# Merged token and attention matrices in a vision-tower kernel: value bias on VectorE, key and query biases on ScalarE, position sum on GpSimd

**Profiler page.** How to read it: one execution, slowest core, us unless ns; L and a number is a source line. 1 busy time by engine, 2 the same in 40 slices (tenths; PEclk the granted TensorE clock), 3 DMA queues, 4 the chain that set the end, 5 groups by cost and what they waited for, 6 DMA issues and landing times. The chain is left out here.

```text
span 1381.2 us, 33034 instructions
## 1 busy us (share of the span) xinstructions
PE 1295.1 (94%) x8946; PEld 1188.9 (86%) x8947; DVE 1184.9 (86%) x3453; ACT 641.1 (46%) x1275; POOL 806.0 (58%) x811
## 2 busy tenths in 40 slices
PE   7799999999999999999999996889999989999995
PEld 6688888888888888888888886889999989999994
DVE  3589999998999989989999898988888878888885
ACT  2122323213223232132231325768877778888882
POOL 1235666656656667566665664655555546665565
PEclk9899999999999999999999999999999999999998
DMA  8501221211212112112121125889999878778872
GB/s 299 180 32 48 73 71 55 88 47 64 79 47 80 63 60 83 47 72 71 52 87 52 63 78 193 282 292 324 334 322 320 297 242 253 249 236 245 246 242 97
DMA packets 84857, 209.34 MB, mean 152 GB/s; under 512 B 15872, under 2 KB 25376, under 8 KB 84256
## 3 DMA queue, kind: packets, MB, share of 16 engines
q1 hardware_dynamic: 58624, 135.20, 31.0%
q0 software_dynamic: 26176, 73.47, 14.1%
HBM read 97.42 MB, written 84.90 MB: 132 GB/s over the span
## 5 line engine op out<-in xcount | busy, mean ns | idle before, releaser
L1407 POOL DMA_INDIRECT records<-rec,place_of x256 | 267.3, 1044 | 130.0 <-issue 67.9
L1646 PE MATMUL pair<-x_hi,w_sb 128*128 128x256 f32 x1152 | 227.7, 290 | 9.3 <-DMA w_sb<-every 8.4
L1667 PE MATMUL pair<-every,g_hi 128*128 x1152 | 223.3, 287 | 9.0 <-DVE raw L1796 6.0
L785 ACT ACTIVATE kt_sb<-pair,key_scale 128x256 f32<-128x256 f32 x128 | 50.1, 474 | 377.0 <-PE pair L551 377.0
L1839 POOL DMA_INDIRECT partial<-raw,row_of x144 | 142.3, 988 | 110.0 <-DVE raw L1796 74.2
L1646 PEld LDWEIGHTS pair<-x_hi,w_sb 128*128 128x128 f32 x1152 | 186.9, 194 | 12.1 <-DMA w_sb<-every 5.4
L1839 POOL DMA_INDIRECT out<-raw,row_of x144 | 144.2, 1002 | 90.2 <-DVE raw L1796 46.0
L1667 PEld LDWEIGHTS pair<-every,g_hi 128*128 128x128 f32 x1152 | 186.9, 194 | 11.2 <-issue 11.0
L1667 PE MATMUL pair<-every,g_lo 128*128 x576 | 164.4, 285 | 0.0
L1646 PE MATMUL pair<-x_lo,w_sb 128*128 128x256 f32 x576 | 164.2, 285 | 0.0
L1709 ACT ACTIVATE pair<-pair,b_sb 128x256 f32<-128x256 f32 x288 | 118.7, 448 | 60.8 <-PE pair L1646 38.4
(11 more groups left out here) (205 smaller groups left out, 3262.6 us busy)
## 6 DMA issues: line engine op xcount, KB each, us to landing
x_in<-records SPq DMA_DIRECT2D x144, 272.0 KB
w_sb<-every SPq DMA_DIRECT2D x72, 512.0 KB
raw<-partial SPq DMA_DIRECT2D x72, 256.0 KB
x_sb<-x_fm SPq DMA_DIRECT2D x32, 512.0 KB, 3.6
records<-rec,place_of POOLq DMA_INDIRECT x258, 2.4
raw<-w SPq DMA_DIRECT2D x16, 256.0 KB, 5.0
records<-pads SPq DMA_DIRECT2D x2, 1904.0 KB
records<-pads SPq DMA_DIRECT2D x14, 272.0 KB
```

The lines of the kernel that those rows point to most:

```text
L1407: pool.indirect_dma_start(records, bass.IndirectOffsetOnAxis(ap=place_of[:, j, n, c:c + 1], axis=0), rec[:, j, c, :], None).then_inc(scatt ...
L1646: mm = pe.matmul(hidden(j)[:, f, rows], w[:, h, k, f * P:(f + 1) * P], x[:, o, k, rows], start=(n == 0), stop=(n == 3 * KC - 1))
L1667: mm = pe.matmul(dst, x[:, o, k, c * P:(c + 1) * P], w, start=(n == 0), stop=(n == 3 * KC - 1))
```

**Timings so far.**

| | before |
|---|---|
| Time, median of 3 runs | 1385.38 us (1381.33 to 1390.58) |
| Time of the profiled execution | 1383.03 us |
| Its span | 1381.2 us |
| PE busy | 1295.1 us (94%) |
| PE weight loads busy | 1188.9 us (86%) |
| VectorE (DVE) busy | 1184.9 us (86%) |
| ScalarE (ACT) busy | 641.1 us (46%) |
| GpSimd (POOL) busy | 806.0 us (58%) |

**Computes.**

```python
h = (patches(x) + pos_emb) @ dense_w + dense_b        # 16 x 1024 x 256
h = concat([cls_tok, h], axis=1)
a = layernorm(h)
q, k, v = rope(a @ W_Q), rope(a @ W_K), a @ W_V
h = h + (q @ k.T * decay_mask) @ v                    # gamma 0.96875
t = layernorm(h)
h = h + t + sum(combine[e] * (gelu(t @ w1[e] + b1[e]) @ w2[e] + b2[e]) for the 2 chosen e)
```

**Change tried.** The layer norm's mean is taken out of the projection's columns ahead of time, and the projection is multiplied into the key, query and value matrices once at the start (`merge`), so that keys, queries and values come straight from the split pixels. The projected block itself is still computed for the residual path. `transpose_a`, `split_a` and `low_a` go, and so do the position products at the start (`position`). GpSimd adds the positions to the pixels (`add_position`) before they are split, two turns ahead and between its rotation of the keys and that of the queries; the split pixels get two buffers. The merged matrices leave biases: ScalarE adds those of keys and queries in place in PSUM, and VectorE adds that of the values while it moves them to SBUF (`take_v`), which ScalarE did before without a bias (`copy_v`). The diff, cut to its core:

```diff
         x_sb = sb("x_sb", [P, KC, W])
-        x_hi = sb("pixels_hi", [P, KC, W], F32R)
-        x_lo = sb("pixels_lo", [P, KC, W], F32R)
+        x_hi, x_lo = [None, None], [None, None]
+        x_hi[0] = sb("pixels_hi0", [P, KC, W], F32R)
+        x_lo[0] = sb("pixels_lo0", [P, KC, W], F32R)
         dense_hi = sb("dense_hi", [P, KC, DX], F32R)
         dense_lo = sb("dense_lo", [P, KC, DX], F32R)
-        posw = sb("posw", [P, S // P, DX])
+        pos_sb = sb("pos_sb", [P, KC, S])
+        sb("pixels_end", [P, 64])
         qkv_hi = sb("qkv_hi", [P, QKV], F32R)
         qkv_lo = sb("qkv_lo", [P, QKV], F32R)
...
                         mm.then_inc(h0_mm, 1)
 
-            def transpose_a(i, j):
-
-                wait(pe, h1_done, 2 * both(i, j, -2))
-                pe.wait_ge(h0_done, 2 * own(i, j))
-                for k in range(KC):
-                    for c in range(TILES):
-                        mm = pe.transpose(pair[3][:, k, c * P:(c + 1) * P], h0[:, j, c, k * P:(k + 1) * P],
-                                          ident_sb[:, :])
-                    mm.then_inc(at_mm, 1)
-
             def features(i, j, m):
 
                 dst, done = ((pair[0], q_mm), (pair[1], k_mm))[m]
-                x = (lambda k: a_hi[:, k, :]), (lambda k: a_lo[:, k, :])
+                x = (lambda k: x_hi[j][:, k, :]), (lambda k: x_lo[j][:, k, :])
                 if m == 1:
 
                     wait(pe, z_done, states_through(i, j, -2) + 2 if lives(i, j, -1) else 0)
...
+            mm.then_inc(turned_mm, 1)
+
+            def merge(dst, weight):
+
+
+                for k in range(KC):
+                    for j in range(KC):
+                        mm = pe.matmul(dst(k), dense_t[:, j, k * P:(k + 1) * P], weight(j), start=(j == 0),
+                                       stop=(j == KC - 1))
+                mm.then_inc(merged_mm, 1)
+
+            merge(lambda k: pair[1][:, k, :], lambda j: query_key(qkv_sb)[:, :, j, :])
+            pe.wait_ge(turned_done, 2)
+            router_columns(pair[2][:, 1, 0:KC * E], value_t).then_inc(ext_mm, 1)
+            pe.wait_ge(cls_turned, 1)
...
-            def position(part, dst):
-                for c in range(TILES):
-                    at = (part * TILES + c) * P
-                    for k in range(KC):
-                        mm = pe.matmul(own_bank(*dst, c), pos_sb[:, k, at:at + P], dense_sb[:, k, :],
-                                       start=(k == 0), stop=(k == KC - 1))
-                mm.then_inc(posw_mm, 1)
...
                     scores(i, j)
-                if lives(i, j, 1):
-                    transpose_a(image(i, j, 1), parity(j, 1))
                 if lives(i, j, 0):
                     state_steps(i, j)
...
-                act.activation(x_hi[:, :, :], x_sb[:, :, :], ACT.Copy).then_inc(x_hi_done, 1)
-
-            def split_a(i, j):
-
-                wait(act, q_mm, 2 * own(i, j, -1))
-                copy_banks(lambda m: a_hi[:, m, :], pair[3], at_mm, 2 * both(i, j, -1), a_hi_done)
-
-            def copy_v(i, j):
-
-                wait(act, o_mm, 2 * own(i, j, -2))
-                for m, buf in enumerate((pair[2], pair[3])):
-                    act.wait_ge(v_mm, 2 * own(i, j, -1) + m + 1)
-                    act.activation(v_sb[j][:, 2 * m:2 * m + 2, :], buf[:, :, 0:DX], ACT.Copy).then_inc(v_done, 1)
+                act.wait_ge(x_summed, own(i, j))
+                wait(act, q_mm, 2 * own(i, j, -2))
+                act.activation(x_hi[j][:, :, :], x_sb[:, :, :], ACT.Copy).then_inc(x_hi_done, 1)
+
+            def add_bias(i, j, m):
+
+                src, mm = ((pair[1], k_mm), (pair[0], q_mm))[m]
+                for f in range(KC):
+                    act.wait_ge(mm, 2 * own(i, j, -1) + f + 1)
+                    act.activation(src[:, f, :], src[:, f, :], ACT.Identity, bias=qk_bias[:, 1 - m, f:f + 1])\
+                        .then_inc(biased, 1)
 
...
...
 
             def turn(i, j):
                 if lives(i, j, 0):
-                    copy_v(i, j)
+                    add_bias(i, j, 0)
+                    add_bias(i, j, 1)
                 if first_turn(i, j):
                     exps(1, 0)
...
                 if lives(i, j, 0):
                     copy_kt(i, j)
-                if lives(i, j, 1):
-                    split_a(image(i, j, 1), parity(j, 1))
                 if is_last(i, j, -1):
                     experts.high_x(act, 0, 1)
                 if lives(i, j, -1):
...
...
 
-            def add_position(i, j):
+            def take_v(i, j):
+
+                if first_turn(i, j):
+                    dve.wait_ge(bias_split, 1)
+                wait(dve, o_mm, 2 * own(i, j, -2))
+                for m, buf in enumerate((pair[2], pair[3])):
+                    dve.wait_ge(v_mm, 2 * own(i, j, -1) + m + 1)
+                    dve.tensor_tensor(v_sb[j][:, 2 * m:2 * m + 2, :], buf[:, :, 0:DX],
+                                      value_bias[:, :].unsqueeze(1).to_broadcast([P, 2, DX]), ALU.add).then_inc(v_done, 1)
+
+            def take_h0(i, j):
 
                 wait(dve, h1_done, 2 * both(i, j, -2))
                 for m, buf in enumerate((pair[0], pair[2])):
                     dve.wait_ge(h0_mm, 2 * own(i, j, -1) + m + 1)
-                    at = j * TILES + 2 * m
-                    dve.tensor_tensor(h0[:, j, 2 * m:2 * m + 2, :], buf[:, :, 0:DX], posw[:, at:at + 2, :], ALU.add)\
-                        .then_inc(h0_done, 1)
+                    dve.tensor_tensor(h0[:, j, 2 * m:2 * m + 2, :], buf[:, :, 0:DX],
+                                      bias_sb[:, :].unsqueeze(1).to_broadcast([P, 2, DX]), ALU.add).then_inc(h0_done, 1)
 
             def first_moments(i, j):
                 dve.wait_ge(h0_done, 2 * own(i, j))
...
             def low_x(i, j):
                 dve.wait_ge(x_hi_done, own(i, j))
 
-                wait(dve, h0_mm, 2 * own(i, j, -1))
-                dve.tensor_tensor(x_lo[:, :, :], x_sb[:, :, :], x_hi[:, :, :].bitcast(F32), ALU.subtract)\
+                wait(dve, q_mm, 2 * own(i, j, -2))
+                dve.tensor_tensor(x_lo[j][:, :, :], x_sb[:, :, :], x_hi[j][:, :, :].bitcast(F32), ALU.subtract)\
                     .then_inc(x_lo_done, 1)
 
-            def low_a(i, j):
-
-                wait(dve, q_mm, 2 * own(i, j, -1))
-                for m in range(2):
-                    dve.wait_ge(a_hi_done, 2 * both(i, j, -1) + m + 1)
-                    dve.tensor_tensor(a_lo[:, m, :], pair[3][:, m, :], a_hi[:, m, :].bitcast(F32), ALU.subtract)\
-                        .then_inc(a_lo_done, 1)
-
             def rotate(i, j, m):
 
 
-                src, mm, tables = ((pair[1], k_mm, 2), (pair[0], q_mm, 0))[m]
+                src, tables = ((pair[1], 2), (pair[0], 0))[m]
                 wait(dve, rope_done, 2 * own(i, j, -1) - 1 + m)
-                dve.wait_ge(mm, 2 * own(i, j))
+                dve.wait_ge(biased, 4 * own(i, j, -1) + 2 + 2 * m)
                 for dst, table in ((by_cos, tables), (by_sin, tables + 1)):
...
...
                     low_x(image(i, j, 1), parity(j, 1))
                 if lives(i, j, 0):
                     rotate(i, j, 0)
+                    take_v(i, j)
                 if lives(i, j, -2):
                     take_logits(both(i, j, -3))
...
                 if lives(i, j, -1):
                     after_retention(image(i, j, -1), parity(j, -1))
                 if lives(i, j, 1):
-                    add_position(image(i, j, 1), parity(j, 1))
+                    take_h0(image(i, j, 1), parity(j, 1))
                 if lives(i, j, -2):
                     take_ranks(both(i, j, -3))
...
                 if lives(i, j, 0):
                     states(i, j, state_tiles(j)[:2])
-                if lives(i, j, 1):
-                    low_a(image(i, j, 1), parity(j, 1))
                 if lives(i, j, 0):
                     states(i, j, state_tiles(j)[2:])
...
...
                 pool.tensor_tensor(dst[:, 0:tiles], var_eps[which][:, 0:tiles], half[:, 0:tiles], ALU.pow)\
                     .then_inc(rstd_done[which], 1)
 
+            def add_position(i, j):
+
+                pool.wait_ge(x_loaded, 16 * own(i, j))
+                pool.tensor_tensor(x_sb[:, :, :], x_sb[:, :, :], pos_sb[:, :, j * W:(j + 1) * W], ALU.add)\
+                    .then_inc(x_summed, 1)
+
             def rotate(i, j, m):
...
+
             def turn(i, j):
                 if lives(i, j, 0):
                     rotate(i, j, 0)
+                if lives(i, j, 2):
+                    add_position(image(i, j, 2), j)
                 if lives(i, j, 0):
                     rotate(i, j, 1)
                 if first_turn(i, j):
```

More of the change, by code:

```diff
@@ L268, in phase1 @@
         s0 = sb("s0", [P, 1])
+        dense_c, bias_c = by_cos[:, 0, :, D:2 * D], by_cos[:, 1, :, D:D + P]
+        a0_t = by_sin[:, 1, 1, 0:D].rearrange("p (k n) -> p k n", k=KC)
+        sums = sb("sums", [P, KC + 1])
+        qk_bias = sb("qk_bias", [P, 2, KC])
+        value_bias = sb("value_bias", [P, DX])
```

(184 more changed lines are left out.)

32 lines of the change are left out of this document (11 added, 21 removed).

**After the run.** The edit cost 6.4% of the run time.

The change made the kernel slower: 1473.76 us (1471.06 to 1480.15, 4 runs) for 1386.18 us before on the same chip, a ratio of 1.0639 with a 95% interval of 1.0586 to 1.0692.

The account below looks back on a forecast made before the run. The turn was taken as set not by PE alone but also by small VectorE steps held during GpSimd's operations, with query rotation and projection queued behind. 1385 + 63 (blocked turns) - 5 (start) = 1443 us, range 1385 to 1462.

Parts of the forecast that it names:

- this mechanism: In the turns, the router's remaining two-operand VectorE steps wait for GpSimd's 2.5 us position add, and the query rotation with them.
- The blocked time: Wait behind the position add: 2.25 of its 2.5 us counted per turn, 63 us over 28 turns.
- The start: Before the turns: shorter without position products and with merged matrices, giving back perhaps 5 us.
- The transposes: Eight fewer a turn on PE, 1.04 us; partly under a wait for ScalarE's key copy, so little leaves the path.
- The faster alternative: Router's small steps slip past the position add, PE's 1.04 us come off turns: about 1350 us; faster by over 1%: 0.16.
- the value bias on VectorE: In each turn, VectorE gets about 1.4 us of work back for adding the value bias.
- the biases on ScalarE: In the turns, ScalarE's new bias passes should end before VectorE wants the keys.
- VectorE's two passes: Two residual passes of the normed tokens leave VectorE each turn, written as 2 x 0.68 = 1.28 us.

**Why the prediction had the sign and the cause right and the size too small.**

Measured were 88 us more; 58 us had been forecast (1443 us), with a range that ended at 1462 us.

**The main cause.** GpSimd's position add of 2.35 us stands right behind its key rotation, where VectorE runs the router's small steps; these do not finish until it ends, and the query rotation and PE's projection queue behind them. With the add moved behind the query rotation and nothing else touched, the kernel took 1387.98 us, as before (1387.73 us). With nothing but such an add put into the kernel before, it took 1460.09 us. The forecast had named this mechanism, from a small router step, "hit", that ended with GpSimd's rotation steps in the profile before. It had named only steps with two operands in SBUF; "taken", a copy with a single one, was held as well (1075 ns on average for 194 before). The Trainium skill, "SBUF — State Buffer", section "SBUF: two separate sides", says that VectorE and GpSimd contend for one pair of SBUF ports as for an exclusive lock, and that the loser blocks until the holder's instruction is over. The trace agrees for the add: two four-column steps took 2.93 us and ended 0.03 us after it. It does not agree for a short power step of GpSimd, inside whose 1.09 us a VectorE step with two SBUF inputs took 0.23 us; there the measurement decides.

**The blocked time.** 2.25 us a turn had been put down for it, 63 us in 28 turns. With PE's clock held up by extra products the turn was 27.02 us for 25.01 us before, which leaves 2.01 us a turn, 56 us, for the blocked time. This term was right in kind and about 7 us high.

**The missing term.** The sum had no price for what PE's longer wait does to PE itself. In nine of fifteen turns the granted clock fell to 0.50 early in the projection behind that wait, as after 2.33 us of idleness at 477.40 us, and VectorE, which reads the projected block next, waited for it (8.4 us in 15 turns where it had not waited). With PE kept busy through the wait by 22 products that are thrown away, the turn was 0.89 us shorter on average and the kernel took 23 us less (1450.60 us). In 28 turns 0.89 us are 25 us. Before, waits of 0.6 to 0.9 us at the same place had left every projection at full pace. Why some of the longer waits bring the fall and others do not stays open: both kinds are 2.1 to 3.6 us long. The Trainium skill, "TensorE: Matmul & The Clock Gate", section "HAM oscillation — how this bites in real kernels", describes a wait, there for a DMA, ahead of each group of matmuls, from which each group starts at half clock. The trace agrees in part: the granted clock was 0.50 from 477.70 to 480.80 us and 1.00 on both sides, but it fell 0.3 us into the projection, and not in every turn.

**The start.** A gain of 5 us had been expected of it, from the position products that go. It lost 7.5 us: the first query rotation began at 64.32 us for 56.81 us, because GpSimd's add ahead of it waited for a load that landed at 62 us. That wait is only a part of it. With the add behind the query rotation the first rotation began at 57.22 us, but the second at 86.82 us for 81.00 us before, which is 5.8 us late (7.0 us in the changed kernel). In between, the add still held a small VectorE step until it ended, and PE ran at a granted clock of 0.77 for 1.00 before. What starts that slow stretch is not shown. The shorter start gave at most 1.6 us: PE's projection in the first turn began at 55.44 us in the changed kernel for 56.99 us before, and with the add moved only at 57.40 us.

Together 56 + 25 + 7.5 is 88.5 us, for 88 us measured; 25 and 12.5 us of it are the two steps that the forecast had missed: the clock, which its sum left out, and the start, 5 us of gain that were 7.5 us of loss.

**The transposes.** Little of PE's 1.04 us had been expected to come off the path. Hardly any did: with the add out of the way the turn was 24.91 us for 25.01 us. In that kernel PE waited for ScalarE's key copy (8.9 us in 16 turns, none before) and a little longer for the query rotation (14.3 us for 12.5 us) instead. The faster alternative, small steps that slip past the add, did not happen; nor did the value bias on VectorE or the biases on ScalarE, together with what was saved, cost anything that shows in the time, as the kernel with all of them and the add elsewhere equals the one before. The forecast's 2 x 0.68 us for VectorE's two passes is 1.36 us and not 1.28 us, which is the busy time of that row for a turn; it entered no sum.

**What to carry to other kernels.**

An elementwise operation given to an idle GpSimd is not free: see which VectorE operations run beside it, since small SBUF operations there can last until GpSimd's ends. Here it cost nothing on balance where VectorE computed the layer norm's statistics, 1.41 us as before, and read the projected block out of PSUM, 0.70 us as with the add elsewhere. In pricing a longer wait of PE, look for the clock that PE has after it, not only at the wait. And an operation on data that arrive by DMA, put in front of one on the critical path in the same queue, makes the path wait for the load, in the first turn at least.

**What had not been expected of the hardware.**

A fill on GpSimd that reads nothing held a VectorE copy with a single SBUF input (fp32 to bf16, 64 columns) for 1.68 us, until the fill's end. The other way round, not every GpSimd operation of a microsecond holds VectorE. In the kernel with the add moved, the timeline of both engines shows:

```profile
479.42 1.09 POOL L1357 TENSOR_TENSOR first_rstd<-var_eps,half 128x4 f32<-128x4 f32 x1
...
479.63 0.23 DVE L1011 TENSOR_TENSOR hit<-iota_sb,chosen 128x64 f32<-128x64 f32 x1
...
480.50 1.26 POOL L1375 TENSOR_TENSOR k_sb<-by_cos,by_sin 128x512 f32<-128x512 f32 x1
...
480.86 0.92 DVE L1024 TENSOR_TENSOR psum<-parts 128x4 f32<-128x4 f32 x1
```

"Hit", with two SBUF inputs, ran in 0.23 us under the power step of four columns (479.42 to 480.51), though that step reads two tensors from SBUF, while "psum" under the rotation step of 512 columns ended at 481.78 with it (481.76). So a GpSimd operation does not hold such a step for its whole span in every case. What is different in the power step was not tried, and spans on POOL in the profile are rough.
